# A transformer block on eight cores: separate orders for the engines behind the last head pair, and GpSimd's additions by head

**Profiler page.** One profiled execution on the slowest core, in us unless ns is written; L12 is line 12 of the kernel. 1 busy time (PEld: TensorE's weight loads), 2 busy tenths in 40 slices (PEclk: granted clock), 3 DMA queues, 4 the chain that ended last, 5 costly groups with the idle time before them and its releaser, 6 DMA issues.

```text
span 535.2 us, 7771 instructions; the slowest of 8 cores (523.4 to 535.2 us)
## 1 busy us (share of the span) xinstructions
PE 496.9 (93%) x2848; PEld 308.9 (58%) x2848; DVE 350.1 (65%) x597; ACT 238.0 (44%) x476; POOL 311.8 (58%) x161
## 2 busy tenths in 40 slices
PE   4997969999999999999999999999999978896997
PEld 4674545544555545545555554555555737786997
DVE  3678839557777786777777778677762056584342
ACT  1251633555455445545445445544545150426270
POOL 2345516686787789578778777957889470201100
PEclk8598989999999999999999999999999897997999
DMA  8500240000200110110120011011003000000001
GB/s 203 175 2 0 96 161 0 2 2 40 52 2 30 33 30 0 42 51 1 41 51 2 10 33 40 2 41 41 0 16 106 1 0 0 2 0 1 21 21 39
DMA packets 12325, 18.58 MB, mean 35 GB/s; under 512 B 5504, under 2 KB 9088, under 8 KB 11776
## 3 DMA queue, kind: packets, MB, share of 16 engines
q1 hardware_dynamic: 11344, 16.44, 10.1%
q10 hardware_dynamic: 944, 1.64, 1.0%
HBM read 12.66 MB, written 1.11 MB: 26 GB/s over the span
## 4 chain that ended last, share of the span: by engine, by line
PE 73%; DVE 10%; ACT 6%; DMA 4%; issue 4%; POOL 3%; ACTq 0%; POOLq 0%
PE O L693 20%; PE T L658 14%; PE M L426 10%; PE M L470 7%; PE T L663 5%; DVE mxp L1109 4%; PE M L542 4%; DMA VS<-in_w_mod 3%; POOL acc L986 3%; PE T L484 3%; PE M L517 3%; PE T L453 2%; ACT hid L892 1%; ACT Pt L855 1%; PE T L542 1%
## 5 line engine op out<-in xcount | busy, mean ns | idle before, releaser
L986 POOL TENSOR_TENSOR acc<-acc,Pt 128x1024 f32<-128x1024 f32 x96 | 230.4, 2400 | 71.1 <-ACT Pt L855 61.6
L1109 DVE TENSOR_REDUCE mxp<-M 128x1 f32<-128x512 f32 x256 | 162.0, 683 | 68.6 <-PE M L470 68.3
L855 ACT ACTIVATE Pt<-T 128x512 f32<-128x512 f32 x256 | 134.9, 601 | 109.3 <-PE T L663 108.3
L693 PE MATMUL O<-Pt,Vp 128*64 128x512 f32 x512 | 123.0, 602 | 0.0
L693 PEld LDWEIGHTS O<-Pt,Vp 128*64 128x64 f32 x512 | 32.4, 136 | 59.1 <-issue 50.1
L470 PE MATMUL M<-k_high,q_high 64*128 64x512 f32 x256 | 62.2, 444 | 1.7 <-DVE k_low L1102 1.6
L470 PEld LDWEIGHTS M<-k_high,q_high 64*128 64x128 f32 x256 | 30.4, 184 | 46.2 <-issue 20.7
L663 PE MATMUL T<-mrows,spread 64*128 64x512 f32 x256 | 53.0, 395 | 3.2 <-DMA mrows<-top 3.2
L911 POOL TENSOR_TENSOR rstd<-ve,neg_half 128x4 f32<-128x4 f32 (+1 forms) x8 | 7.8, 975 | 82.0 <-DVE ve L1023 82.0
L658 PE MATMUL T<-q_high,k_high 64*128 64x512 f32 x256 | 55.0, 409 | 0.0
L986 POOL TENSOR_TENSOR acc<-Pt 128x1024 f32<-128x1024 f32 x16 | 39.0, 2438 | 24.3 <-ACT Pt L855 24.1
(11 more groups left out here) (171 smaller groups left out, 759.3 us busy)
## 6 DMA issues: line engine op xcount, KB each, us to landing
Vp<-VS SPq DMA_DIRECT2D x8, 512.0 KB, 2.9
rb<-inverse_sums SPq DMA_DIRECT2D x14, 256.0 KB, 4.0
w_sb<-in_w SPq DMA_DIRECT2D x2, 1024.0 KB, 7.3
xt<-in_x SPq DMA_DIRECT2D x2, 512.0 KB, 8.9
VS<-in_w_mod ACTq DMA_DIRECT2D x1, 1024.0 KB, 16.3
wp<-in_w_pair SPq DMA_DIRECT2D x8, 128.0 KB, 6.2
cos_sin<-in_rope SPq DMA_DIRECT2D x1, 1024.0 KB, 12.9
wo<-in_w_out SPq DMA_DIRECT2D x1, 1024.0 KB, 4.9
```

The lines of the kernel that those rows point to most:

```text
L693: mm = pe.matmul(OB[DH * h:DH * h + DH, :], Vp[u][:, k, DH * h:DH * h + DH], Pt[:, (2 * i + h) % P_RING, :], start=(k == 0), stop=(k == NT ...
L855: act.activation(Pt[:, j % P_RING, :], bank[:, :], ACT.Exp, scale=SCALE).then_inc(t_used, 1)
L986: pool.tensor_tensor(sl, Pt[:, before:before + 2, :] if k == 1 else sl, Pt[:, j % P_RING:j % P_RING + 2, :], ALU.add).then_inc(add_done, 1)
L1109: dve.tensor_reduce(mxp[:, part, at, m % 2:m % 2 + 1], filled("max", p, n, h)[:, :], AX.X, ALU.max)\
```

**Timings so far.**

| | before |
|---|---|
| time, median of 3 runs | 536.43 us (536.18 to 538.27) |
| the profiled execution's own time | 537.03 us |
| its span, slowest core (core 7) | 535.2 us |
| spans of the 8 cores | 523.4 to 535.2 us |
| TensorE matmul, busy | 496.9 us, 93% |
| VectorE, busy | 350.1 us, 65% |
| ScalarE, busy | 238.0 us, 44% |
| GpSimd, busy | 311.8 us, 58% |
| the chain that ended last | PE 73%, DVE 10%, ACT 6%, DMA 4%, issue 4%, POOL 3% |

**Computes.**

```python
# S = 1024, D = 256, 16 heads of 64, 1024 hidden
mod = (silu(c) @ wmod).reshape(8, 6, 1, -1); sa, ca, ga, sb, cb, gb = mod[:, 0..5]
ga, gb = (2 * (g >= 0) - 1) * maximum(abs(g), 0.25) for both
h = layernorm(x) * (1 + ca) + sa
x = x + ga * attn(h)      # h = LN(h); q, k, v = up(down(h)); rope; softmax(q k / 8) v; @ w_out.T + residual
h = layernorm(x) * (1 + cb) + sb
# ffn: lt = h[1:17]; even, odd = lt[::2], lt[1::2]; m1, m2 = outer products of even and odd rows
hid = gelu(h @ (W1 + scale * m1).T + b1)
x = x + gb * (hid @ (W2 + scale * m2).T + b2)
```

**Change tried.** The single list `TAIL` becomes four: the order of TensorE's items, that of the `M` banks, that of VectorE and that of ScalarE. TensorE takes quarter 1 of the output projection in two parts of one row tile each, before and after the first two LoRA products, and the column sums behind both; in the last pair the first transpose moves from slot 30 to slot 31, behind two value products. The cast of W1 and W2 to their high part moves from VectorE to ScalarE, and the low part becomes an item of its own. The second norm becomes two items on VectorE, statistics and shift, with other items allowed between them, and the shift is one instruction a tile instead of one for both. Gelu and the low part of the hidden layer go by halves of a quarter. GpSimd adds each head's Exp tile (128 x 512) by itself instead of both heads' in one instruction, and takes the bias rows in another order. The loads of W1 and W2 (1 MB each) are issued within the second head pair instead of ahead of the first.

```diff
-        (23, "out", 0), (None, "norm", 0), (30, "turn", 0), (None, "spread", 0)]
+        (23, "out", 0), (None, "norm", 0), (31, "turn", 0), (None, "spread", 0)]
...
-TAIL = [("column", 1), ("lora", 0), ("lora", 1), ("h3_low", 0), ("out", 1), ("norm", 1), ("inverse", 1), ("ffn1", 0),
-        ("turn", 1), ("lora", 2), ("lora", 3), ("out", 2), ("norm", 2), ("ffn1", 1), ("turn", 2), ("ffn2", 0), ("out", 3),
-        ("norm", 3), ("ffn1", 2), ("turn", 3), ("ffn2", 1), ("ffn1", 3), ("ffn2", 2), ("ffn2", 3), ("ffn2", 4)]
+TAIL_PE = [("out part", 0), ("lora", 0), ("lora", 1), ("out part", 1), ("column", 1), ("ffn1", 0), ("inverse", 1), ("turn", 1),
+           ("lora", 2), ("lora", 3), ("out", 2), ("ffn1", 1), ("turn", 2), ("ffn2", 0), ("out", 3), ("ffn1", 2),
+           ("turn", 3), ("ffn2", 1), ("ffn1", 3), ("ffn2", 2), ("ffn2", 3), ("ffn2", 4)]
+TAIL_M = [("lora", 0), ("lora", 1), ("out", 1), ("column", 1), ("inverse", 1), ("lora", 2), ("lora", 3), ("out", 2),
+          ("ffn2", 0), ("out", 3)] + [("ffn2", n) for n in range(1, 5)]
+TAIL_DVE = [("h3_low", 0), ("lora", 0), ("lora", 1), ("w_low", 0), ("out", 1), ("statistics", 1), ("column", 1), ("w_low", 1),
+            ("shift", 1), ("inverse", 1), ("lora", 2), ("lora", 3), ("h3_low", 1), ("w_low", 2), ("w_low", 3), ("out", 2),
+            ("statistics", 2), ("hidden", 0), ("shift", 2), ("hidden", 1), ("hidden", 2), ("hidden", 3), ("h3_low", 2),
+            ("ffn2", 0), ("out", 3), ("statistics", 3), ("shift", 3), ("hidden", 4), ("hidden", 5), ("h3_low", 3),
+            ("ffn2", 1), ("hidden", 6), ("hidden", 7), ("ffn2", 2), ("ffn2", 3), ("ffn2", 4)]
+TAIL_ACT = [("w_high", 0), ("w_high", 1), ("gelu", 0), ("norm", 1), ("gelu", 1), ("turn", 1), ("w_high", 2), ("w_high", 3),
+            ("gelu", 2), ("norm", 2), ("gelu", 3), ("turn", 2), ("gelu", 4), ("norm", 3), ("gelu", 5), ("turn", 3),
+            ("gelu", 6), ("gelu", 7)]
+assert [item for item in TAIL_DVE if item in TAIL_M] == TAIL_M
...
-            sp.wait_ge(base_done, 2)
-            sp.dma_start(w1_sb[:, :, :], w1).then_inc(w12_in, 16)
-            sp.dma_start(w2_sb[:, :, :], w2).then_inc(w12_in, 16)
-
...
+                if p == 1:
+                    sp.wait_ge(base_done, 2)
+                    sp.dma_start(w1_sb[:, :, :], w1).then_inc(w12_in, 16)
+                    sp.dma_start(w2_sb[:, :, :], w2).then_inc(w12_in, 16)
...
-            def out_proj(q):
+            def out_proj(q, parts=range(TPQ)):
...
-                for t in range(TPQ):
+                for t in parts:
...
-                mm.then_inc(m_ready, 1)
+                if TPQ - 1 in parts:
+                    mm.then_inc(m_ready, 1)
...
-                    pe.wait_ge(w_split, 2 * (2 * i * P // HALF + 1))
+                    pe.wait_ge(w_split, 2 * i * P // HALF + 1)
...
-                pe.wait_ge(w_split, 8)
+                pe.wait_ge(w_split, 4)
...
-            for what, n in TAIL:
-                if what == "column":
+            for what, n in TAIL_PE:
+                if what == "out part":
+                    out_proj(1, range(n, n + 1))
+                elif what == "column":
...
+            def cast_w(n):
+
+                act.wait_ge(m_used, M_AT["lora", NP - 1, n] + 1)
+                second, part = n // (LORA // TPL), n % (LORA // TPL)
+                full, high = ((w1_sb, w1_h), (w2_sb, w2_h))[second]
+                cols = slice((HALF, P)[second] * part, (HALF, P)[second] * (part + 1))
+                act.activation(high[:, :, cols], full[:, :, cols], ACT.Copy).then_inc(w_high, 1)
+
+            def gelu(n):
+
+                q = n // 2
+                if q >= 2 and n % 2 == 0:
+
+                    act.wait_ge(m_ready, M_AT["ffn2", NP - 1, q - 2] + 1)
+                    act.wait_ge(hid_low, (q - 1) * NH // 2)
+                for i in range(n % 2 * 2, n % 2 * 2 + 2):
+                    bank = filled("ffn1", q, i)
+                    for s in range(2):
+                        f = 2 * i + s
+                        taken = act.activation(hid[:, q % 2, f, :], bank[:, s * QT:(s + 1) * QT], ACT.Gelu,
+                                               bias=b1_t[:, f:f + 1])
+                    taken.then_inc(t_used, 1)
+                    act.wait_ge(t_used, T_AT["ffn1", q, i] + 1)
+                    act.activation(hid_h[:, q % 2, 2 * i:2 * i + 2, :], hid[:, q % 2, 2 * i:2 * i + 2, :], ACT.Copy)\
+                        .then_inc(hid_high, 1)
...
-                    pool.wait_ge(t_used, T_AT["score", p, j + 1] + 1)
+                    pool.wait_ge(t_used, T_AT["score", p, j] + 1)
                     if k > 1:
                         pool.wait_ge(add_done, ADDS * p + n)
                     elif p > 1:
 
                         pool.wait_ge(t_ready, T_AT["sum", p - 2, 1] + 1)
-                    sl = acc[:, p % 2, :, half * HALF:(half + 1) * HALF]
-                    before = (j - 2) % P_RING
-                    pool.tensor_tensor(sl, Pt[:, before:before + 2, :] if k == 1 else sl,
-                                       Pt[:, j % P_RING:j % P_RING + 2, :], ALU.add).then_inc(add_done, 1)
+                    for h in range(2):
+                        if h:
+                            pool.wait_ge(t_used, T_AT["score", p, j + 1] + 1)
+                        sl = acc[:, p % 2, h, half * HALF:(half + 1) * HALF]
+                        added = pool.tensor_tensor(sl, Pt[:, (j - 2 + h) % P_RING, :] if k == 1 else sl,
+                                                   Pt[:, (j + h) % P_RING, :], ALU.add)
+                    added.then_inc(add_done, 1)
             pool.wait_ge(biased_row, 1)
             for q in range(QUARTERS):
                 if q >= len(ROOT_AT):
                     inverse_root(("x1", q))
-                if q:
-                    for at in range(2)[q > 1:]:
-                        add_bias(q - 1 + at)
+                add_bias(q)
 
...
-            def second_norm(q):
-                statistics(("x1", q), xres)
-                shift_of(("x1", q))
+            def second_shift(q):
+
+                dve.wait_ge(rstd_done, NORMS.index(("x1", q)) + 1)
+                for t in range(q * TPQ, (q + 1) * TPQ):
+                    made = dve.tensor_scalar(shift[:, t:t + 1], mv[:, t, 0:1], rstd[:, t:t + 1], -1.0, ALU.mult, ALU.mult)
+                made.then_inc(shifted, 1)
 
...
-                dve.wait_ge(m_used, M_AT["lora", NP - 1, n] + 1)
+
+            def low_of_w(n):
+
+                dve.wait_ge(w_high, n + 1)
+                second, part = n // (LORA // TPL), n % (LORA // TPL)
                 whole, cols = ((w1_sb, w1_h, w1_l), (w2_sb, w2_h, w2_l))[second], (HALF, P)[second]
                 full, high, low = (w[:, :, cols * part:cols * (part + 1)] for w in whole)
-                dve.tensor_copy(high, full).then_inc(w_split, 1)
-                dve.wait_ge(w_split, 2 * n + 1)
                 dve.tensor_tensor(low, full, high.bitcast(f32), ALU.subtract).then_inc(w_split, 1)
...
-            def low_of_hidden(q):
-                for i in range(NH // 2):
+            def low_of_hidden(n):
+                q = n // 2
+                for i in range(n % 2 * 2, n % 2 * 2 + 2):
```

More of the change, by code:

```diff
@@ L138, in m_order @@
                 units.append(m_unit(p, what, n))
-    return units + [(what, NP - 1, n) for what, n in TAIL if what not in ("norm", "turn", "ffn1", "h3_low")]
+    return units + [(what, NP - 1, n) for what, n in TAIL_M]
 def t_order():
@@ L152, in t_order @@
                       for slot, what, n in step_items(p) if taken_by_act(what, p) and own_place(p, slot) == i]
-    for what, q in TAIL:
+    for what, q in TAIL_PE:
         units += [("turn", 0, q)] if what == "turn" else \
@@ L306, in build @@
         odd_done, spread_done = sem("odd_done"), sem("spread_done")
+        w_high = sem("w_high")
         w_split, h3_low, hid_high, hid_low = (sem(n) for n in ("w_split", "h3_low", "hid_high", "hid_low"))
@@ L876, in _ @@
             output(NP - 1, 1)
-            for what, q in TAIL:
-                if what == "turn":
-                    take_turn(q)
-                elif what == "norm":
[L882 to L887, removed]
-                    for i in range(NH // 2):
[L889 to L897, removed]
+            def cast_w(n):
[4 more added lines that the diff above has]
+                act.activation(high[:, :, cols], full[:, :, cols], ACT.Copy).then_inc(w_high, 1)
@@ L899, in _ @@
+            for what, n in TAIL_ACT:
+                if what == "w_high":
+                    cast_w(n)
+                elif what == "turn":
+                    take_turn(n)
+                elif what == "norm":
+                    normalised_x1(n)
+                else:
+                    gelu(n)
         @block.gpsimd
@@ L1287, in _ @@
                     elif what == "norm":
-                        second_norm(n)
+                        statistics(("x1", n), xres)
+                        second_shift(n)
                     elif what == "spread":
@@ L1302, in _ @@
```

(25 more changed lines are left out.)

**Effect.** The edit saved 3.7% of the run time.

The changed kernel took 517.27 us (median of 4 runs, 513.47 to 519.55) against 536.69 us for the kernel before beside it: a ratio of 0.963, 95% interval 0.959 to 0.967.

A forecast was written before the change was run, and what follows sets the result against it. TensorE was taken to set the end behind the last head pair, from about 440 us. The sum was 536.4 - 11.5 (tail waits and low clock, net) - 1 (loads) = 524 us, range 518 to 531.

The forecast's parts named there:

- 7.2 us ahead of the second norm's transposes: Tail: TensorE waits 7.2 us while ScalarE finishes a quarter's Gelus and VectorE all LoRA splits before the next residual.
- 2.7 us ahead of the column sums: Tail: TensorE's column sums wait 2.7 us for GpSimd's last addition; counted as removable.
- 5.6 us of low clock: Two stretches around or behind stops run at granted clocks of 0.78 and 0.75, costing 5.6 us; counted as removable.
- a third of the 17.5 us: About 6 us given back: residual, statistics, GpSimd's root and shift remain a chain; the first W split needs ScalarE.
- 11.5 were forecast: Net gain, mostly behind the last head pair: at best 17.5 us, less about 6 us given back.
- the loads of W1 and W2, taken as 1 us: Early kernel: a row transfer sharing their queues held TensorE 3.2 us; 1 us taken off, as another transfer may be held.
- the 2.0 us ahead of the first transpose: The first transpose waits 2.0 us for an Exp; counted as removable.
- GpSimd's additions by head: Head pairs: two cost 2.55 us against 2.40, 17 us of work in all, but TensorE hardly waits for it.
- The strongest rival: GpSimd's 17 us shows through the Exp-tile ring in every pair, eats 12.5 us, ends at 541 us; slower 0.03.

**Why the time fell further than forecast.**

**The main cause is the order of the queues behind the last pair.** The tail went from 92.9 to 79.9 us on the mean of the eight cores, 13.0 of the 19.4 us. It needs both new orders. With TensorE's new order but VectorE's and ScalarE's old one (and the W casts on VectorE), the tail took 91.1 us; with the new orders but the column sums first on TensorE again and quarter 1 of the projection whole, 89.9 us. With the rest of the change in place, either order alone leaves a gain of 2 to 3 us, both together give 13.0, since undoing either costs 10 to 11: 9.3 us of waits in the tail in the one and 7.7 in the other instead of 1.5, and around them products at a lower clock (a mean granted clock of 0.65 over 8.6 us in the one, 0.79 over 24.6 us in the other, 1.00 in the changed kernel). The casts' move to ScalarE is 1.4 of the 13.0 us. TensorE's order has in part to hide what the change itself brings: GpSimd's last addition ended 1.0 to 2.6 us behind the last value product before, and ends 5.9 us behind it in the changed kernel, on every core. What either order would bring without the other parts of the change was not run.

**Right: which waits end the tail's stops.** The prediction took 7.2 us ahead of the second norm's transposes and 2.7 us ahead of the column sums from the rows, and 5.6 us of low clock around them. Of the two waits and the low clock next to nothing is left: in the tail TensorE waits 1.3 us for the LoRA diagonals and 0.2 us for the norm, and the clock is 0.99 to 1.00 in each of its stretches.

**Wrong: that a third of the 17.5 us would be given back, about 6 us.** The prediction added waits and low clock to 17.5 us, then took 6 us off for the dependent chain from the residual to the norm and for the W casts now on ScalarE; the runs show 2.8 us given back (17.5 less the 14.7 of tail and last pair). This step is the largest part of the miss: of the 7.0 us between forecast and result, 3.2 are here (13.0 + 1.7 us in tail and last pair, where 11.5 were forecast), 2.0 in the loads and 1.6 ahead of the first score, by the means of the eight cores. On the slowest core of either trace the tail lost 15.0 us, and the new waits in it are 1.5 us instead of the 6 taken off. The residual, the statistics, GpSimd's root and the shift are a chain of some 5 us indeed, but that chain now runs while TensorE has 5.8 us of products with W1 for the quarter before. Beside these products the chain costs TensorE 0.2 us, and that can be read from the rows: with the norm itself, the chain of quarter 2 lasted from 460.1 to 466.0 us, TensorE's products beside it as long. The casts on ScalarE cost nothing: back on VectorE they made the tail 1.4 us longer.

**Wrong in its size: the loads of W1 and W2, taken as 1 us.** The first pair fell by 3.0 us, from 52.1 to 49.1, and with the loads back at the front alone it took 52.8 us and the kernel 521.1. TensorE's wait for the first row transfer was 3.2 us with the loads in front and 0.9 without them; the second pair, into which they went, stays at 44.8 us. I discounted the wait by two thirds for a harm later that does not come.

**Right in size, wrong in cause: the 2.0 us ahead of the first transpose.** The wait went, and the last pair fell by 1.7 us, but not because the transpose moved behind two value products: with it back in its place the last pair is as short and the tail 1.1 us shorter still. The wait was for the norm's shift, which took 2.34 us on VectorE while GpSimd added; in its new form, two instructions with one input tensor, it takes 0.34 us, beside joint additions too. The row of the wait named an Exp as its releaser; in ScalarE's queue that Exp stood right behind the norm, ahead of which ScalarE had idled 3.1 us for the shift. This cause is argued from the rows, and from the transpose and the joint additions, neither of which brought the wait back when undone alone; the old shift was not put back by itself. That the size came out right was luck. A second shift of this kind stood in the tail before: that of quarter 1 took 1.25 us on every core beside GpSimd's bias addition of 1.29, and takes 0.34 in the changed kernel, where no GpSimd instruction runs beside it.

**Right: GpSimd's additions by head are paid for and not felt.** The prediction priced them at 2.55 us against 2.40 for a joint one; it is 2.59, GpSimd's busy time rose from 311.8 to 337.4 us, and six of eight pairs take 44.8 us before and after. The strongest rival, that this work shows through the ring of Exp tiles, is refuted; with joint additions put back the kernel took 0.967 (0.960 to 0.975) of the time before, against 0.963 (0.959 to 0.967) with those by head. Not felt holds only behind TensorE's new order: the additions by head end 1.5 us later than joint ones behind the last value product (5.9 against 4.4 us), and with the column sums first TensorE waits 6.0 us for them.

**Not the change: 1.6 us ahead of the first score.** The mean time to the first score product lay between 62.2 and 64.2 us in all eight traces, and single cores between 58.8 and 69.0. As the slowest core sets the time, this start spreads the single runs. Pairs 2 to 7, and in the changed kernel the tail, agree to some tenths of a microsecond from core to core, and are the better measure of a part of a few microseconds; the first and the last pair spread by 2 to 4 us, and there the mean of eight cores is the measure (last pair 51.4 us before, 48.5 to 49.7 in the seven traces with the new shift).

**What to carry to other kernels.**

Where several engines take their work from one list, each waits for the other's slowest item: look in the chain of waits for work that stands in a queue ahead of the item that TensorE needs, not for the engine that is named last. Price a stop of TensorE with the slow products behind it, and expect two changes that each remove one of two stops to be worth little alone (2 to 3 us each here, 13.0 together). A new dependent chain cost next to nothing here, as TensorE had work as long beside it (close to 6 us each), so compare the two lengths before taking a share off.

**What the runs showed of the hardware.**

A stop of 5 to 6 us cost about one and a half times its length: around 6.0 us of waiting for GpSimd the clock averaged 0.79, and products that take 13.7 us of TensorE's time at 1.00 took 17.2; behind 4.6 us of waiting for the norm four transposes and 48 products took 8.6 us at 0.65 that take 6.4 at 1.00. The records know two levels, 0.5 and 1.0 of full speed, which are 1.2 and 2.4 GHz. The Trainium skill, page "TensorE: Matmul & The Clock Gate", section "HAM oscillation — how this bites in real kernels", describes this: TensorE falls to the lower level in a long wait, and the work behind the wait starts slow; these traces agree, with 0.65 to 0.80 in the stretches around the stops.

A tiny VectorE instruction can cost as much as a whole addition of GpSimd: 128 x 2 elements with two input tensors took 2.34 us beside a GpSimd addition of 2.39 us, 1.25 beside one of 1.29, and 0.16 with GpSimd idle; as two instructions of 128 x 1 with one input tensor each, the same work took 0.34 us, beside additions of 1.30 us and of 2.40. The Trainium skill, page "SBUF — State Buffer", section "SBUF: two separate sides", says that a VectorE operation with two SBUF inputs and a GpSimd operation that reads SBUF exclude each other from a shared pair of ports for a whole instruction; the 2.34 us and the 1.25 us agree with that.
